# One queue for a mask stream, and one semaphore for each half of a weight load

## What was changed

All mask pieces are loaded by SyncE; before, the odd ones were loaded by ScalarE. The two halves of a weight load signal two semaphores instead of one, each half carries the waits that only the first carried, and the matmuls of the second product wait for both halves by name.

```diff
@@ sems
-                for n in ("dC", "dM0", "dM1", "dW0", "dW1", "dX0", "dX1",
+                for n in ("dC", "dM0", "dM1", "dW0", "dW1", "dV0", "dV1",
+                          "dX0", "dX1",
@@ rec_mask_pieces
-                t_d = E("sync" if idx % 2 == 0 else "scalar", fd,
-                        waits=[seg_tok.get(((idx - 2) // 8, (idx - 2) % 8))],
+                t_d = E("sync", fd, waits=[seg_tok.get(((idx - 2) // 8, (idx - 2) % 8))],
                         inc="dM%d" % (idx % 2), amt=16)
@@ rec_weight_casts
+            base_w = [main_tok.get((j - 2, TC - 1)),
+                      wm_tok.get(j - 2)] + list(extra_waits)
             for hh in range(2):
...
-                toks.append(E("gpsimd", fd,
-                              waits=[main_tok.get((j - 2, TC - 1)),
-                                     wm_tok.get(j - 2)] + list(extra_waits) if hh == 0 else [],
-                              inc="dW%d" % par, amt=16))
+                toks.append(E("gpsimd", fd, waits=list(base_w),
+                              inc=("dW%d" % par) if hh == 0 else ("dV%d" % par),
+                              amt=16))
@@ rec_mains
                 w = [wm_tok.get(j) if phase == 3 else cast_tok[j],
+                     None if phase == 3 else cast_half_tok[j][0],
```

## The program it belongs to

```python
def attn(data, mask, weight, bias):          # mask and weight are 4096 x 4096
    Nb, Kb = N // 32, K // 32
    bm = mask.reshape(Nb, 32, Kb, 32).sum(axis=(1, 3)) > 0
    wb = weight.reshape(Nb, 32, Kb, 32) * bm[:, None, :, None].astype(weight.dtype)
    return jnp.einsum('bsk,nk->bsn', data, wb.reshape(N, K)) + bias

def ffn(x, W_up, gate_w, expert_bias, lora_A, lora_B):
    ...
    base_out = jnp.einsum('bth,oh->bto', x, W_up)
    ...                                       # top-1 expert of 4, rank-8 update
    return base_out + delta.reshape(B, T, H)

x = L0_attn_data                              # (1, 8192, 4096)
x = x + _layernorm(attn(_layernorm(x), mask, weight, bias))
x = x + _layernorm(ffn(_layernorm(x), W_up, gate_w, expert_bias, lora_A, lora_B))
```

## Where the time went without the edit

| what | value |
|---|---|
| time, median of 2 runs | 1865.77 us |
| profiled execution, its own time | 1866.17 us |
| span of its slowest core | 1864.6 us |
| PE busy | 1117.8 us (60%) |
| DVE busy | 603.1 us (32%) |
| ACT busy | 355.5 us (19%) |
| DMA mring<-mw on the chain that ended last | 16% |
| PE pm L380 on the same chain | 39% |

### Its profile

The page is one execution under the profiler, slowest core; times in us unless marked ns, Lnnn a source line. Parts: engine busy times, 40 slices in busy tenths (PEclk is TensorE's granted clock), DMA queues, the critical chain, the costliest instruction groups (busy, mean ns, idle before and its releaser), DMA issues.

```text
span 1864.6 us, 25891 instructions; the slowest of 8 cores (1856.8 to 1864.6 us)
## 1 busy us (share of the span) xinstructions
PE 1117.8 (60%) x9240; PEld 874.7 (47%) x9240; DVE 603.1 (32%) x861; ACT 355.5 (19%) x1185; POOL 79.9 (4%) x96
## 2 busy tenths in 40 slices
PE   0121395666666777666694222229999999999900
PEld 0010174444445555444473111117777777777700
DVE  2476644334333334344326444430000000000480
ACT  2011111111111111111122232322222222222200
POOL 1000000000000000000000000000000000000141
PEclk9999998888888888888897555559999999999955
DMA  8802244455544444444444344422242333324189
GB/s 208 295 23 79 57 125 104 123 136 136 136 122 116 125 125 110 127 110 117 124 97 138 134 155 116 166 105 46 46 82 55 69 69 69 69 54 83 46 285 346
DMA packets 39997, 220.41 MB, mean 118 GB/s; under 512 B 4850, under 2 KB 4866, under 8 KB 21442
## 3 DMA queue, kind: packets, MB, share of 16 engines
q0 software_dynamic: 11792, 84.46, 22.5%
q1 hardware_dynamic: 14114, 67.18, 10.5%
q10 hardware_dynamic: 13968, 67.12, 10.1%
HBM read 252.86 MB, written 33.55 MB: 154 GB/s over the span
## 4 chain that ended last, share of the span: by engine, by line
PE 47%; DVE 20%; DMA 19%; issue 8%; ACT 4%; DVEq 1%; ACTq 1%; POOLq 0%; POOL 0%; SPq 0%
PE pm L380 39%; DMA mring<-mw 16%; PE pt L215 4%; DVE psj_i L307 4%; DVE wmb L351 4%; DVE sums_h L258 2%; ACT junk L530 2%; PE pm L394 1%; DVE xbst L273 1%; DMA mo<-x 1%; DVE mo L544 1%; DMA y<-wmb 1%; DVE cmp L568 1%; DVEq L686 1%; PE pm L387 1%
## 5 line engine op out<-in xcount | busy, mean ns | idle before, releaser
L380 PE MATMUL pm<-wmb,fm 128*128 128x256 bf16 x8192 | 963.8, 277 | 257.5 <-ACT junk L408 221.1
L380 PEld LDWEIGHTS pm<-wmb,fm 128*128 128x128 bf16 x8192 | 796.8, 99 | 401.4 <-issue 298.8
L400 ACT ACTIVATE mo<-pm 128x256 bf16<-128x256 f32 x256 | 98.3, 384 | 996.4 <-DVE psj_i L307 430.5
L307 DVE TENSOR_REDUCE psj_i<-mring 128x32 int32<-128x1024 int32 x128 | 156.2, 1220 | 323.8 <-DMA mring<-mw 317.5
L215 PE MATMUL pt<-identb,xbst 128*128 128x128 bf16 x288 | 44.9, 288 | 218.1 <-DVE xbst L273 183.7
L186 DVE TENSOR_REDUCE st_d<-acc_s 128x1 f32<-128x16 f32 x8 | 1.4, 170 | 489.1 <-ACT junk L408 488.3
L351 DVE TENSOR_TENSOR wmb<-wmb,bmpj 128x4096 bf16<-128x4096 bf16 x32 | 141.6, 4426 | 15.1 <-DMA wmb<-bw 12.0
L215 PEld LDWEIGHTS pt<-identb,xbst 128*128 128x128 bf16 x288 | 24.7, 115 | 238.3 <-issue 231.9
L215 PE MATMUL pt<-identb,mo 128*128 128x128 bf16 x224 | 39.7, 288 | 107.0 <-DVE mo L544 98.5
L408 ACT ACTIVATE junk<-pm 128x256 bf16<-128x256 f32 x256 | 98.3, 384 | 24.1 <-ACT mo L400 0.7
L215 PEld LDWEIGHTS pt<-identb,mo 128*128 128x128 bf16 x224 | 19.3, 115 | 127.4 <-issue 126.8
(11 more groups left out here) (120 smaller groups left out, 413.9 us busy)
## 6 DMA issues: line engine op xcount, KB each, us to landing
wmb<-bw POOLq DMA_DIRECT2D x32, 1024.0 KB, 10.1
mring<-mw SPq DMA_DIRECT2D x64, 512.0 KB, 3.9
mring<-mw ACTq DMA_DIRECT2D x64, 512.0 KB, 4.7
wmb<-bu POOLq DMA_DIRECT2D x32, 1024.0 KB, 7.6
mo<-x POOLq DMA_DIRECT2D x12, 1024.0 KB, 25.4
xst<-x SPq DMA_DIRECT2D x10, 1024.0 KB, 6.8
xmid<-xst ACTq DMA_DIRECT2D x10, 1024.0 KB, 3.9
fm<-xmid SPq DMA_DIRECT2D x8, 1024.0 KB, 11.9
```

Of the source, the lines that this page charges most:

```text
L307: return e.tensor_reduce(out=psj_i32[:, (j % 2) * 256 + pc * 32:(j % 2) * 256 + (pc + 1) * 32], in_=mring[idx % 2][:, :].rearrange("p (g w ...
L380: return e.matmul(bank[0:128, 0:NS], fm[:, k * 1024 + i * 128:k * 1024 + i * 128 + 128], wmb[wpar][:, k * NS:(k + 1) * NS], start=(k == 0) ...
L400: return e.activation(out=mo[:, i * 4096 + j * NS:i * 4096 + (j + 1) * NS], in_=bank[0:128, 0:NS], func=AF.Identity, accum_out=acc_s[:, i ...
```

## On the chip

Run time went down by 9.9%.

The changed kernel takes 1683.07 us where the kernel before takes 1866.09 us in the same rounds: a ratio of 0.9009, with a 95% interval of 0.8983 to 0.9034. The forecast was 1655 us with a range of 1630 to 1705.

The account below looks back on a forecast made before the run. The prediction took the mask chain, 33 to 36 us per block, to bound the masked phase; savings of 191 us from gaps, some 15 from restarts and some 5 at the start gave about 1655 us, range 1630 to 1705.

Parts of the forecast that it names:

- the 13 gaps go: Masked phase: TensorE's 13 gaps of 17.16 us, evictions behind mask loads on ScalarE, vanish; 13 x (17.2 - 2.5) = 191 us.
- the mask chain takes over as the limit: Each masked block: the mask chain, 41 us before against roughly 32 us of matmul, can replace the gaps as TensorE's wait.
- the transfers allow a faster block: Masked phase: weight and mask queues together need about 27 us per block, so transfers permit the shorter block.
- what the mask chain leaves: Each masked block: about half the chain's 9.62 and 8.70 us waits remain; chain 33 to 36 us, TensorE waits 1 to 4.
- the split halves help: Masked blocks: weight halves requested together as soon as the previous block ends help shorten the mask chain; no separate size given.
- the restart after a gap: First matmul group after each gap: slow, 5.29 us against a mean of 3.8; removing the gaps saves some 15 us more.
- the start and the second product: Start: some 5 us saved, second weight half no longer holding up loads of x; second matmul phase should not move.
- The slower case: Masked blocks: eight pieces in one queue, 10 us each, lengthen the chain to some 55 us; about 1920 us; slower 0.02.

## Looking back

### Why the prediction was right, and the term that was mis-sized

**The main cause.** The kernel gained because ScalarE no longer stands in its program order on mask loads with the PSUM evictions behind them. In the kernel before, each block filled its four PSUM banks and TensorE then waited some 17 us for an eviction, 221.1 us in all; after, none of TensorE's idle is put down to an eviction. With the mask loads alone moved to SyncE the kernel took 1664.05 us against 1867.16, 203 us less; with the weight halves alone split it took 1849.52. With the loads left on SyncE and only the wait put back on ScalarE, on tiny operations that took 18.6 us in all, the time rose from 1683.07 to 1797.1; when the odd loads were also held until ScalarE reached that point, it rose to 1832.44. Waiting evictions are thus worth 114 us and late requests 35, together 149 of the 166 us that lie between the split halves alone (1849.52) and the whole change.

The Trainium skill, "DMA: Bandwidth & Descriptors", section "Issuing engines are not separate DMA queues", says that transfers started by several engines run on the same 16 DMA engines, and that spreading them saves only issue time. The runs fit it as far as they go: 1832.44 us with one queue and both waits, 1849.52 with two queues, and no loss from using one.

**Right: the 13 gaps go.** The prediction read them as program order, not as slow evictions. In the timeline of the kernel before, the eviction ahead of TensorE's restart took 0.39 us and had itself waited 31 us for VectorE's mask sums, of which it uses nothing:

```profile
659.89 0.39 ACT L400 ACTIVATE mo<-pm 128x256 bf16<-128x256 f32 x1 [31.15 <-DVE psj_i L307]
```

**Right: the mask chain takes over as the limit, and the transfers allow a faster block.** TensorE now waits for the mask sums, 11 times and 52.8 us. The DMA share rose from 0.45 to 0.64 over the first product. The forecast put the transfers at about 27 us per block; a block took 51.2 us before, so the 110 us that it read hold 2.15 blocks and the figure is 25 us. After, a block takes 36.9 us and the transfers are again 25 us of it (36.3% and 31.0% of 110 us).

**Mis-sized: what the mask chain leaves.** The prediction allowed 2.5 us per block, 13 x 2.5 = 32.5 us, from a chain of 33 to 36 us, and counted on the weight halves being requested together as a help. A mask chain is the time from a block's first matmul to the end of the second masking multiply. Measured were 52.8 us and, in the block from 491 to 530 us, a chain of 38 us. Spread evenly that is about 4 us per block, the end of the 1 to 4 us that the prediction allowed; in fact seven waits of 5.30 to 9.70 us, in every second block of the slowest core, make up 47.1 us. The failed step is that the split halves help: mask pieces wait longer beside two halves in flight than beside one. With the loads moved and the halves left one after the other, the longest wait for a piece was 7.6 us instead of 15.1, TensorE's wait was 27.0 us, the chain of the block at 475 us took 34 us (474.6 to 509.0), and the time was 1664 us, 9 from the 1655 that was forecast for the whole change. With pieces of an eighth (7/8 of the mask reading left out in 14 of the 16 blocks) the wait was 11.6 us and the time 1632.52, so 41 of the 52.8 us were the pieces' transfers.

**Mis-sized: the restart after a gap.** Expected were 15 us; the main matmuls' busy time fell by 9.2 us, 963.8 to 954.6. Before, the 13 first groups after a gap took 5.26 to 5.79 us where a running group takes 3.65. After, TensorE still waits before 11 blocks, and the groups behind the seven longer waits took 4.90 to 6.44 us; behind a wait of 3.21 us the group ran at 3.65. The granted clock agrees: in the mean 0.85 of full speed over the first product before, 0.95 after, between the levels of 1.2 and 2.4 GHz.

**Right: the start and the second product.** The first main matmul of the slowest core came at 229.04 instead of 233.38 us, 4.3 us where some 5 were expected. That the size fits so well is partly luck: the start differs from core to core, and in the mean of the eight it moved from 231.2 to 227.9 us, 3.3 us. That it comes from the split halves is borne out: with the loads alone moved the mean was 233.3, with the halves alone split 229.5. The second product's closing matmuls span 509.7 us and spanned 509.6.

**The sum.** Gap less new wait 221.1 - 52.8 = 168.3, busy time 9.2, start 4.3: 181.8 us. The two profiled spans differ by 1864.6 - 1682.9 = 181.7 us. Each of the three terms came out below its forecast (191, 15 and 5 us), by 29 us together, close to the 28 us between 1655 and 1683; no error covered another.

**The slower case did not come.** It had all eight pieces landing one after the other at 10 us in one queue. In the blocks after the first, only the first piece that had not landed when the block began came near that (5.56 to 15.06 us, 11.77 in the block from 491 us); later ones of that block waited about 2 us.

**Open.** The 17 us between 1832.44 us (loads on SyncE, both waits back) and 1849.52 us (loads on ScalarE) are not attributed: they may belong to the second queue, or to SyncE issuing the odd loads in another order than ScalarE did. Nor does a run show why the split halves alone made the gaps 12 us shorter.

### What to carry to other kernels

A transfer that waits for a ring slot belongs in the stream of an engine with nothing urgent behind it. When TensorE waits for an eviction of 0.4 us, look at what that eviction stood behind: here ScalarE was 19% busy, and its order cost some 10% of the time. Two parts of one change are worth timing apart: the split semaphores gave 18 us while the evictions were the limit and took 19 us once the mask chain was.

### What had not been expected of the hardware

In the kernel with pieces of an eighth, VectorE waited 9.06 us for a piece of 64 KB beside two weight halves of 2 MB each requested just before, although the piece went through another queue than the halves and such a piece landed 2.0 us after its request in the median; in the changed kernel a piece of 512 KB cost 11.77 us in the same place. Cutting the piece eightfold thus took off less than a quarter of that wait. The other blocks of that kernel show much the same: 8.70 to 14.37 us, against 9.86 to 15.06 in the blocks of the changed kernel that begin with the weights' request. The Trainium skill, "DMA: Bandwidth & Descriptors", section "Queues, rings and completion order", says that each DMA engine takes turns between queues by whole packets; a small transfer would then still wait for packets of the large one. That agrees with these waits, but no run here separates packets.
